# An expert's first weights brought into their tile buffer by an on-chip DMA from SyncE instead of a ScalarE copy

## The diff under test

ScalarE's copy goes. In its place SyncE issues, for each tile, one DMA that reads the expert's 4 KB of each partition from `w1_split` and writes them to the tile's buffer of `w1_now` (512 KB over the 128 partitions). It waits for the table where a stage begins, for the split weights at tile 0, and from tile 2 on until the up matmuls of the tile two before, which read the same buffer, have ended. TensorE waits for this DMA instead of ScalarE. SyncE's stream of row loads and weight loads is one: it issues the weights of tile n-3 and then the rows of tile n.

```diff
-        w1_now_ok = sem("w1_now_ok")
+        w1_in = [sem(f"w1_in{b}") for b in range(2)]
...
-            for n in range(MOE_TILES):
+            def tile_weights(n):
+
+                if n in STAGE_AT:
+                    sp.wait_ge(table_ok, 2 * stage_of(n) + 2)
+                e = sp.value_load(tab_e[0:1, n:n + 1], min_val=0, max_val=EXPERTS - 1)
+                if n == 0:
+                    sp.wait_ge(w_lo_ok, 2)
+                if n >= 2:
+                    sp.wait_ge(upped, 2 * n - 2)
+                sp.dma_start(w1_now[:, n % 2].rearrange("p s k f -> p s (k f)").bitcast(F32),
+                             w1_split[:, :, bass.ds(e, 1), :, :].rearrange("p s a k f -> p s (a k f)").bitcast(F32)).then_inc(w1_in[n % 2], 16)
+
+            X_AHEAD = 3
+            for n in range(MOE_TILES + X_AHEAD):
+                if n >= X_AHEAD:
+                    tile_weights(n - X_AHEAD)
+                if n >= MOE_TILES:
+                    continue
                 if n in STAGE_AT:
                     s = STAGE_AT.index(n)
                     sp.wait_ge(table_ok, 2 * s + 2)
...
                     n = t + 1
-                    pe.wait_ge(w1_now_ok, n + 1)
+                    pe.wait_ge(w1_in[n % 2], 16 * (n // 2 + 1))
                     pe.wait_ge(slots_low_ok, n + 1)
...
                     e = act.value_load(tab_e[0:1, n:n + 1], min_val=0, max_val=EXPERTS - 1)
-                    if n == 0:
-                        act.wait_ge(w_lo_ok, 1)
-                    act.copy(w1_now[:, n % 2], w1_split[:, :, bass.ds(e, 1), :, :].rearrange("p s a k f -> p s (a k) f")).then_inc(w1_now_ok, 1)
                     sa.did(act.copy(bias_now[:, n % 2, :], eb1[:, bass.ds(2 * e, 2)]))
```

## The computation

```python
logits = tokens @ router_w.T                       # 3125 tokens, 8 experts
probs = softmax(logits)
rw, re = top_k(probs, 2)
rw = rw / max(sum(rw, -1), 1e-12)
combine = zeros((N, 8)).at[arange(N)[:, None], re].set(rw)
out = tokens
for e in range(8):
    h = gelu(tokens @ w1[e] + b1[e])               # 256 x 256
    y = h @ w2[e] + b2[e]                          # 256 x 256
    out = out + combine[:, e:e + 1] * y
```

## Where the time went without the edit

| | us |
|---|---|
| time, median of 3 runs (lowest to highest) | 712.48 (711.29 to 712.53) |
| span of the profiled execution | 707.9 |
| PE busy in it | 568.2 (80%) |
| DVE busy | 500.1 (71%) |
| ACT busy | 357.9 (51%) |
| POOL busy | 135.8 (19%) |

### Profiler output for the unedited kernel

One profiled execution on the slowest core, in us unless ns is written; L12 is line 12 of the kernel. 1 busy time (PEld: TensorE's weight loads), 2 busy tenths in 40 slices (PEclk: granted clock), 3 DMA queues, 4 the chain that ended last, 5 costly groups with the idle time before them and its releaser, 6 DMA issues.

```text
span 707.9 us, 13494 instructions
## 1 busy us (share of the span) xinstructions
PE 568.2 (80%) x4972; PEld 502.0 (71%) x4972; DVE 500.1 (71%) x1127; ACT 357.9 (51%) x648; POOL 135.8 (19%) x132
## 2 busy tenths in 40 slices
PE   0979983597999999999999999978667879999500
PEld 0235442477999999997899999967556779999500
DVE  6792988737999999995656654434753898888534
ACT  0024864468777777771211124144426758999300
POOL 2000000000000000000000000237437477666500
PEclk9999997689999999999999999999975999999855
DMA  7999999900423554100047675443453255554098
GB/s 184 245 284 283 283 282 282 321 0 2 200 118 150 233 234 175 60 1 2 1 161 305 260 317 208 171 153 95 135 173 105 76 171 174 159 153 135 15 253 289
DMA packets 80157, 121.16 MB, mean 171 GB/s; under 512 B 8573, under 2 KB 68770, under 8 KB 78429
## 3 DMA queue, kind: packets, MB, share of 16 engines
q1 hardware_dynamic: 70621, 107.03, 49.5%
q0 software_dynamic: 9472, 13.27, 5.8%
HBM read 50.00 MB, written 72.21 MB: 173 GB/s over the span
## 4 chain that ended last, share of the span: by engine, by line
PE 62%; DVE 21%; DMA 6%; ACT 6%; issue 3%; SPq 1%; POOL 0%; ACTq 0%; POOLq 0%; DVEq 0%
PE psB L1349 22%; DVE hot L731 7%; PE psB L1548 6%; PE psC L1570 4%; PE psC L1252 4%; DMA back<-expert_out 3%; PE psC L1349 3%; PE psA L1264 3%; PE psD L1264 3%; DMA acc<-in_x_dram 3%; PE psD L1411 2%; PE psD L1570 2%; PE psA L1531 2%; ACT counts L1603 1%; PE psD L1362 1%
## 5 line engine op out<-in xcount | busy, mean ns | idle before, releaser
L1349 PE MATMUL psB<-hs,counts 125*128 125x256 f16 x1600 | 211.0, 274 | 0.0
L1349 PEld LDWEIGHTS psB<-hs,counts 125*128 125x128 f16 x1600 | 172.6, 140 | 0.9
L731 DVE TENSOR_TENSOR hot<-iota_j,places 128x2048 bf16<-128x2048 bf16 x128 | 154.9, 1223 | 19.2 <-PE psA L1264 11.7
L614 POOL DMA_INDIRECT expert_slots<-rows,place x50 | 66.4, 1327 | 76.7 <-issue 44.0
L603 POOL IOTA row_of<- 128x25 f32 x1 | 0.2, 238 | 418.0 <-DVE acc L781 418.0
L1603 ACT CAST counts<-psA 128x1000 f16<-128x1000 f32 x64 | 63.3, 989 | 15.2 <-PE psA L1264 15.2
L1603 ACT CAST counts<-psD 128x1000 f16<-128x1000 f32 x64 | 63.6, 994 | 12.5 <-PE psD L1264 12.4
L1264 PE MATMUL psA<-hot 128*128 128x125 bf16 x512 | 49.5, 220 | 12.9 <-DVE hot L731 7.1
L1548 PE MATMUL psB<-xT_hi,w_now 128*128 128x256 f32 x256 | 49.9, 297 | 6.0 <-ACT w_now L1789 3.0
L1264 PEld LDWEIGHTS psA<-hot 128*128 128x128 bf16 x512 | 38.1, 98 | 22.8 <-DVE hot L731 12.4
L1349 PE MATMUL psC<-hs,counts 125*128 125x256 f16 x400 | 53.5, 275 | 0.0
(11 more groups left out here) (316 smaller groups left out, 1043.8 us busy)
## 6 DMA issues: line engine op xcount, KB each, us to landing
expert_slots<-zeros SPq DMA_DIRECT2D x8, 3536.0 KB, 30.1
kept_counts<-counts SPq DMA_DIRECT2D x6, 4000.0 KB, 12.6
counts<-kept_counts SPq DMA_DIRECT2D x6, 4000.0 KB, 12.6
xs<-expert_slots SPq DMA_DIRECT2D x32, 272.0 KB, 2.9
back<-expert_out SPq DMA_DIRECT2D x5, 1120.0 KB
w_raw<-in_L_ffn_w_dram SPq DMA_DIRECT2D x2, 2048.0 KB, 9.3
acc<-in_x_dram SPq DMA_DIRECT2D x1, 2800.0 KB
out_dram<-acc SPq DMA_DIRECT2D x5, 560.0 KB
```

What stands on the lines that cost most here:

```text
L614: pool.indirect_dma_start(slots[:, :], bass.IndirectOffsetOnAxis(place[0:PT, j, n:n + 1], 0), rows[0:PT, c, d, :], None).then_inc(spread[s ...
L731: v.tensor_tensor(hot[:, slot].rearrange("p g w n s -> p (g w) n s"), iota_j[:, :, :].unsqueeze(1).to_broadcast([P, 2 * pairs, P, PAIR]), ...
L1349: m = pe.matmul(sum_bank(g, d), counts5[0:PT, buf, a, d, :], hs2[0:PT, a, :, :].rearrange("p q f -> p (q f)"), start=first, stop=last, ski ...
```

## Forecast, written ahead of the run

The prediction took TensorE to bound the expert loop from 600 us, with DMA queues coming to their limit. Terms 1.5 + 2.5 - 0 to 1 gave some 4 us more: 716.5 us, ranging from 710 us to 724 us or more.

## Timing with the edit

Run time went up by 0.78%.

The changed kernel took 716.96 us (median of 6, 714.96 to 722.22) beside 711.91 us for the one before. The ratio is 1.0078, with a 95% interval of 1.0047 to 1.0108: slower by about 5.5 us (3.3 to 7.7). The profiled execution took 714.96 us, and its span is 713.2 us.

What follows compares the result with a forecast made beforehand.

Steps and rivals of the forecast that it cites:

- a slip of 1.5 us at the new stages: Where new stages begin in the expert loop: weights queued behind late row loads cost about 1 us plus perhaps 0.5 us.
- TensorE bounds the steady loop, and ScalarE's freed time is worth nothing there: Expert loop from 600 us: matmuls end to end, 3.27 us a tile; dropping ScalarE's 1.05 us copy gains nothing there.
- The DMA doubles the traffic to about 315 GB/s and costs 2 to 3 us of late weights in the steady stretch: Steady expert loop: 512 KB more a tile raises some 155 to about 315 GB/s; slipping tiles cost 2 to 3 us.
- a weight DMA was to take 1.8 to 2.3 us of all DMA engines: Expert loop, each tile: transfer time of the added 512 KB, scaled from row loads or long zero stores.
- Tile 5 misses its matmuls by about 1 us: Second stage: tile 5's weights, behind tile 7's rows issued at 567.60 us, land 4 us later, about 1 us late.
- Another 0.5 us at the third stage: Tile 10's weights stand behind the rows of tile 12, issued at 585.40 us, and lose perhaps 0.5 us.
- The copy's going gives back 0 to 1 us: Early expert loop: TensorE waits about 3 us for the copy; part stays because VectorE is late too; 0 to 1 us gained.

## Looking back

### Why the prediction came out right in sum, and where its steps did not

Forecast: slower, 716.5 us, from a steady loss of 2 to 3 us, a slip of 1.5 us at the new stages, and a gain of 0 to 1 us. Measured: 716.96 us beside 711.91, ratio 1.0078 (1.0047 to 1.0108).

The main cause is one stall of about 9 us. The changed SyncE issues in one stream the rows of tile n and the weights of tile n-3, so the weights of tile 5 stand behind the rows of tile 7, which wait for a table that VectorE makes at 564.05 us. They were issued at 566.03 us and landed at 572.15; TensorE idled for 8.85 us, and its next 12 matmuls took 2.94 us instead of 1.64, as its granted clock was 0.50 over them. With the weights of tiles 5 and 6 put ahead of those rows, and not a byte less, the start of tile 5's up matmuls lagged the kernel before by -0.4 us instead of 6.8. With only the high half of the weights brought (the low half left out) and the order kept, the kernel took 1.0032 times the one before (1.0001 to 1.0062); with the high half alone and the order mended, 0.9981 (0.9962 to 0.9999).

- *TensorE bounds the steady loop, and ScalarE's freed time is worth nothing there.* Right: ScalarE went from 18.90 to 13.16 us in 20 us, and TensorE's work from 600 to 620 us was as before (19.72 and 19.79 us).
- *The DMA doubles the traffic to about 315 GB/s and costs 2 to 3 us of late weights in the steady stretch.* Right in the traffic, 310 GB/s at a share of 0.92, and in the size: 2.4 us were lost from tile 16 to tile 31, though 1.4 us in a second profile. The weights that came late landed after 5.1 to 5.7 us where about 4.8 us were free, not 5.1. With half of the bytes these waits were gone. One term under this step was too large: a weight DMA was to take 1.8 to 2.3 us of all DMA engines, a share of 0.7 more, and took 1.2 us by the rise of its queue's share over 68 us (from 32.2% to 68.6%, with 20 of them), or 1.4 us by its own packets. The Trainium skill, "DMA: Bandwidth & Descriptors" (Bandwidth, Where 436 GB/s comes from), puts the ceiling for transfers between places in SBUF at 435 GB/s. The 310 GB/s, a mix of such transfers with loads and scatters, lie under it; no run here shows a ceiling being met, only a landing time that grew from 3.1 us at best to 5 and more.
- *Tile 5 misses its matmuls by about 1 us.* This step failed: it lost 6.8 us by tile 5 and 8.5 us by tile 6. The mechanism was named, and its size was wrong for two reasons. The matmuls at 571.26 us in the kernel before, taken for tile 5's, were tile 6's; tile 5's began 3.75 us earlier, as the row below shows. And the landing was put at 4 us and was 6.1, between row loads and the spreading of tokens. These 3.75 and 2.1 us, with the 1 us forecast, make up the 6.8 us. That the idle stretch would also lower the clock was not in the sum; it added 1.3 us in the up matmuls of tile 5, a part of what was lost between tiles 5 and 6.

```profile
567.51 0.48 PE L1548 MATMUL psB<-xT_hi,w_now 128*128 128x256 f32 x2 [1.77 <-issue]
```

- *Another 0.5 us at the third stage.* Not seen in the changed kernel, as the first stall hid it: the lag even fell from tile 6 to 12. With the first stall mended, 2.5 us were lost between tiles 8 and 10, of which TensorE waited 1.3 us for the weights of tile 10, behind tile 12's rows. With the low half left out as well, that wait was 1.9 us and TensorE's only one for weights.
- *The copy's going gives back 0 to 1 us.* This step failed too: with neither copy nor DMA the kernel took 3.0 us less (1.3 to 4.6), won by tile 11, where TensorE isn't full. The forecast had seen TensorE wait 3.0 us for the copy and counted on VectorE to keep most of it. At that place, tile 7, VectorE kept 1.6 us and 1.4 came back; the rest was won in the tiles behind it. Which chain through ScalarE gave those up was not tested.

The two misses have opposite signs. By tile 16 the changed kernel lagged by 6.0 us (6.4 in a second profile), with the gain of the dropped copy already in it, where the forecast's terms, 1.5 less 0 to 1, give 0.5 to 1.5: about 5 us of net loss were missed. The total came near the mark all the same because the end, behind the last tile's up matmuls, was 1.1 us shorter, for a reason that stays open, and because the start of the loop moves from execution to execution (2.1 us earlier in the profiled one), in both kernels. Timed again beside the kernel before, the change cost more (ratio 1.0098, 1.0063 to 1.0134). So the direction was earned, and the closeness of 716.5 to 716.96 us is in part luck.

### What to carry to other kernels

A DMA takes its place in the issuing engine's program order, and so waits for whatever the DMA ahead of it waits for (here it cost TensorE 8.85 us of idling, and moving two DMAs forward removed it): when a second stream is merged into a queue, list for each issue what must be ready before everything ahead of it, and put the needs that come late (a table, a spread) last. To price such a wait, count the tiles in the trace, from the first, before taking a row for tile n; an off-by-one here was 3.75 us. And an engine's work that nobody waits for in the steady stretch can still be worth 3 us in the ramp, so read the two stretches apart.

### What the runs showed of the hardware

The landing of a 512 KB DMA from SBUF to SBUF was 3.1 us at best, 4.1 us as a median and 7.7 us at worst over one loop, and its packets took 1.2 to 1.4 us of all 16 DMA engines (20 of them raised a queue's share over 68 us from 32.2% to 68.6%). It made others land later as well: row loads went from 2.9 to 3.6 us at a DMA share of 0.88 (590 to 656 us), and were at 2.8 us at a share of 0.69, with half of the bytes. An idle stretch of 8.85 us on TensorE cost 1.3 us more in the 12 matmuls behind it (2.94 instead of 1.64 us), at a granted clock of 0.50.
